# Reordering one block of causal attention on TensorE: both score groups side by side, the two transpose groups around them

## The chip, the cores and the metric

The kernel runs on one core of a Trainium2 chip. The metric is the device time of one execution in microseconds (us). TensorE multiplies matrices and writes to PSUM; VectorE, ScalarE and GpSimd work beside it, each through its own queue in order, and wait for one another by semaphores.

## The reference

A transformer layer on x of shape (4, 1024, 128), all in float32: causal attention with 16 heads of 64, then a mixture of 8 experts (4 chosen for each token) and a shared expert, each behind a layer norm and added to x. Only the attention is touched:

```python
x = layernorm(x)
q, k, v = x @ Wq, x @ Wk, x @ Wv                 # 16 heads of 64
s = q * 64**-0.5 @ k.T                           # (4, 16, 1024, 1024)
p = where(causal_mask, 0, exp(s - max(s)))       # max over the whole row, masked part included
out = (p @ v) / (sum(p) + 1e-8)
x = x + out @ Wo + bo
```

## The kernel before

The 16 heads of a batch are handled in pairs, so there are 4 x 8 = 32 pairs (index `n`). A pair has 8 blocks (index `e`; `block = 8 * n + e`, 256 in all). A block is two steps: one **long** tile of 128 query rows (`k = 0`) and one **short** tile (`k = 1`) of one head. `GROUPS` matches tiles so that the two together always need 9 key tiles: in blocks e = 0 and 1 tiles 7 and 0, in 2 and 3 tiles 4 and 3, in 4 and 5 tiles 6 and 1, in 6 and 7 tiles 5 and 2. Blocks with even `e` work for one head of the pair, odd ones for the other.

What one step goes through, with the queue that does it:

1. TensorE, `scores_of(block, k)`, line 894: three pairs of matmuls (a split of each float32 factor into a high and a low part) write the full score row of 1024 keys to `s_ps[k]`. The two matmuls of a pair use the two halves of the array's rows and start together. The group waits until ScalarE's exponential of the step one block before has read `s_ps[k]` (`exp_done`).
2. VectorE, lines 641 to 658: row maximum over 1024 columns, the mask of the diagonal tile, and one block later the reciprocal of the row sum.
3. ScalarE, `exps`, line 441: exponential of the (tile + 1) x 128 unmasked columns into `probs`, with the row sum.
4. GpSimd, `scale`, line 360: `probs` times the reciprocal.
5. TensorE, `transposes(block, k)`, line 905: (tile + 1) x 2 small transposes of `probs` into the PSUM tile `turned`. It runs two blocks after the scores. There is one `turned`, so each group of transposes waits until ScalarE has copied the one before (`t_taken`).
6. ScalarE, `take_T`, line 450: copies `turned` into `probsT`.
7. TensorE, `values`, line 929: half of the products with v for a finished group of two blocks, into `o_ps`.

Beside these, each block has one `unit`: part of the projection for the next pair (lines 853 and 862, "fill" below), or the output projection of the pair before. It lands in the PSUM bank `m_ps`. ScalarE's `take_unit` copies a fill out, and the next unit waits for that; `take_heads` copies `o_ps`. GpSimd's `split` and then SyncE's DMAs bring the copied queries and keys into the layouts that the next pair's scores read.

The order on each queue is written out by hand. TensorE's loop before:

```python
scores_of(block, 0)
if block >= 2: transposes(block - 2, 0)
scores_of(block, 1)
unit(n, e)
if block >= 4: values((block - 4) // 2, block % 2 == 1)
if block >= 2: transposes(block - 2, 1)
```

Of the kernel before, what the change touches and what calls it, by code (L numbers as in the profile page):

```python
# [19 lines left out]

STEPS = 16
BLOCKS = STEPS // 2
P_SLOTS = 6
LAG_DOWN = 2

# [20 lines left out]
def build(nc, x, Wq, Wkv, Wo, bo, gate_wT, bias, Wg, Wu, Wd, Wg_s, Wu_s, Wd_s, out):  # L46
    B, N, D = x.shape
    INNER = Wq.shape[1]
    DH = 64
    HP = INNER // P  # L50
    PAIRS = B * HP
# [20 lines left out]
    with ctx:  # L72
# [127 lines left out]
        exp_done = sem("exp_done")  # L200
        den_summed = sem("den_summed")
        rden_ready = sem("rden_ready")
        scaled = sem("scaled")
        t_ready = sem("t_ready")
        t_taken = sem("t_taken")
        pv_done = sem("pv_done")
        o_taken = sem("o_taken")
        projected = sem("projected")
# [124 lines left out]
        @block.gpsimd  # L333
        def _(pool):
            nc.gpsimd.memset(ident[:], 0.0)
            nc.gpsimd.memset(later[:], 0.0)
            nc.gpsimd.memset(earlier[:], 1.0).then_inc(consts_set, 1)
            pool.wait_ge(consts_set, 1)
            nc.gpsimd.affine_select(out=ident[:], in_=ident[:], compare_op=ALU.not_equal, fill=1.0,
                                    base=0, pattern=[[-1, P]], channel_multiplier=1)  # L340
            nc.gpsimd.affine_select(out=later[:], in_=later[:], compare_op=ALU.is_ge, fill=MASKED,
                                    base=0, pattern=[[-1, P]], channel_multiplier=1)
            nc.gpsimd.affine_select(out=earlier[:], in_=earlier[:], compare_op=ALU.is_gt, fill=0.0,
                                    base=0, pattern=[[1, E], [-1, E]],
                                    channel_multiplier=0).then_inc(consts_done, 1)

            def add_bo(b):
                pool.wait_ge(normed_ready, 2 * b + 2)
                nc.gpsimd.tensor_tensor(
                    stream[:, b * TB:(b + 1) * TB, :], stream[:, b * TB:(b + 1) * TB, :],  # L350
                    bo_all[:].unsqueeze(1).to_broadcast([P, TB, D]), ALU.add).then_inc(bo_added, 1)

            pool.wait_ge(w_loaded, CONST_LOADS * 16)
            add_bo(0)

            def scale(block, k):
                s = 2 * block + k
                t, pr = tile_of(block, k), probs[s % P_SLOTS]
                pool.wait_ge(rden_ready, block + 1)
                nc.gpsimd.tensor_scalar(pr[:, 0:(t + 1) * P], pr[:, 0:(t + 1) * P],  # L360
                                        rden[:, s % STEPS:s % STEPS + 1], 1.0,
                                        ALU.mult, ALU.mult).then_inc(scaled, 1)

            def split(m, what, c):
                i = PARTS.index((what, c))
                high, rest = (q_high, q_low) if what == "q" else (k_high, k_low)
                pool.wait_ge(wide_ready, (m - 1) * 4 + i + 1)
                nc.gpsimd.tensor_scalar(high[m % 2][:, half(c)], wide[i % 2][:], 1.0, 1.0,
                                        ALU.mult, ALU.mult).then_inc(high_ready, 1)
                pool.wait_ge(high_ready, m * 4 + i + 1)  # L370
                nc.gpsimd.tensor_tensor(rest[m % 2][:, half(c)], wide[i % 2][:],
                                        high[m % 2][:, half(c)].bitcast(F32), ALU.subtract).then_inc(low_ready, 1)

            for n in range(PAIRS):
                for e in range(BLOCKS):
                    for k in range(2):
                        scale(n * BLOCKS + e, k)
                    if UNITS[e][0] in "qk" and n + 1 < PAIRS:
                        split(n + 1, *UNITS[e])
                    if n == 0 and e in (2, 4, 7):  # L380
                        add_bo((2, 4, 7).index(e) + 1)

            def weigh(g, par, j):
                n = g * GT + j
                pool.wait_ge(f_sig, n + 1)
                if j == 0:
                    pool.wait_ge(f_weight, g + 1)
                sg = sig[j % 2][:, 0:EI].rearrange("p (e i) -> p e i", e=E)
                nc.gpsimd.tensor_tensor(sg, sg, weight[par][:, j, :].unsqueeze(2).to_broadcast([P, E, I]),  # L389
                                        ALU.mult).then_inc(f_sigw, 1)  # L390

            def low_T(g, par):

                pool.wait_ge(f_T_taken, g + 1)
                nc.gpsimd.tensor_tensor(ffn_T_low[par], ffn_T[par], ffn_T_high[par].bitcast(F32),
                                        ALU.subtract).then_inc(f_T_low, 1)

            def group(g, par, cur, prev, nxt):
                if not cur and nxt:
                    low_T(g + 1, 1 - par)  # L400
                for j in range(GT):
                    if cur:
                        weigh(g, par, j)
                    if cur and nxt and j == 1:
                        low_T(g + 1, 1 - par)

            all_groups(pool, group)
# [3 lines left out]
        def _(sc):  # L411
# [24 lines left out]
                take_v(0, c, first_bank["v", c])  # L436
            def exps(block, k):
                s, t = 2 * block + k, tile_of(block, k)
                at_least(sc, t_ready, s - P_SLOTS + 1)
                sc.wait_ge(max_ready, s + 1)  # L440
                nc.scalar.activation(probs[s % P_SLOTS][:, 0:(t + 1) * P], s_ps[k][:, 0:(t + 1) * P],  # L441
                                     ACT.Exp, bias=neg_max[:, s % STEPS:s % STEPS + 1],
                                     accum_out=exp_sum[:, s % STEPS:s % STEPS + 1]).then_inc(exp_done, 1)

            def take_T(block, k):
                group, t = block // 2, tile_of(block, k)
                row = GROUPS[group % 4][0] + 1 if k == 0 else 0
                at_least(sc, pv_done, group - 2)
                sc.wait_ge(t_ready, 2 * block + k + 1)
                nc.scalar.copy(  # L450
                    probsT[group % 3][:, row:row + t + 1, block % 2, :].rearrange("p j (r q) -> p r j q", r=2),
                    turned[:, :, 0:(t + 1) * DH].rearrange("p r (j q) -> p r j q", q=DH)).then_inc(t_taken, 1)

            def take_wide(m, what, c):
                i = PARTS.index((what, c))
# [20 lines left out]
            for n in range(PAIRS):  # L476
                for e in range(BLOCKS):
                    block = n * BLOCKS + e
                    if block > 0:
                        exps(block - 1, 1)  # L480
                        take_unit(*divmod(block - 1, BLOCKS))
                    if n > 0 and e % 4 == 0:
                        take_heads(n - 1, e // 4)
                    if block >= 2:
                        take_T(block - 2, 0)
                    exps(block, 0)
                    if block >= 2:
                        take_T(block - 2, 1)
                    if n == PAIRS - 1 and e == 4:
                        sc.wait_ge(w_wide_loaded, 2 * 16)  # L490
                        nc.scalar.copy(w_high[:], w_wide).then_inc(w_high_ready, 1)
            end = PAIRS * BLOCKS
            exps(end - 1, 1)
            take_heads(PAIRS - 1, 0)
            for block in (end - 2, end - 1):
                for k in range(2):
                    take_T(block, k)
            take_heads(PAIRS - 1, 1)
            sc.wait_ge(var_ready, 3)
            nc.scalar.activation(std[:, 0:TILES - TB], var[:, 0:TILES - TB],  # L500
# [334 lines left out]
        def _(pe):  # L835
# [60 lines left out]

            def transposes(block, k):
                slot = (2 * block + k) % P_SLOTS
                pe.wait_ge(scaled, 2 * block + k + 1)
                at_least(pe, t_taken, 2 * block + k)  # L900
                for j in range(tile_of(block, k) + 1):
                    for r in range(2):

                        rows = slice(r * DH, (r + 1) * DH)
                        last = nc.tensor.transpose(turned[:, r, j * DH:(j + 1) * DH],  # L905
                                                   probs[slot][rows, tile_cols(j)], ident[rows, rows])
                last.then_inc(t_ready, 1)

            def values(group, second):
                n, g = divmod(group, 4)  # L910
# [1 line left out]
                every, some = products(g), (slice(middle(g), None) if second else slice(0, middle(g)))  # L912
                buf = probsT[group % 3]
                if not second:
                    pe.wait_ge(t_taken, 4 * group + 4)
                    pe.wait_ge(v_taken, n * 2 + 2)
                    if g % 2 == 0:
                        at_least(pe, o_taken, n * 2 + g // 2)
# [70 lines left out]
            for n in range(PAIRS):  # L989
                for e in range(BLOCKS):  # L990
                    block = n * BLOCKS + e
                    scores_of(block, 0)
                    if block >= 2:
                        transposes(block - 2, 0)
                    scores_of(block, 1)
                    unit(n, e)
                    if block >= 4:
                        values((block - 4) // 2, block % 2 == 1)
                    if block >= 2:
                        transposes(block - 2, 1)  # L1000
            end = PAIRS * BLOCKS
            for block in (end, end + 1):
                for k in range(2):
                    transposes(block - 2, k)
                values((block - 4) // 2, block % 2 == 1)
            pe.wait_ge(added, 2 * PAIRS - 2)
# [121 lines left out]
```

## Time and profile before

| | |
|---|---|
| median of 3 runs | 1336.17 us (1332.76 to 1336.26) |
| the profiled execution | 1334.56 us, span 1332.4 us |
| TensorE busy | 1274.7 us, 96% |
| VectorE, ScalarE, GpSimd busy | 976.3, 899.1, 662.6 us |

The span runs from the first to the last instruction of one execution; some 2 us lie around it. Times in a timeline are counted from the start of the span. The attention blocks take up the span from about 28 to 1158 us. A matmul's start is what the profile records; its end is modelled, so starts are compared below. Weight loads stand apart as PEld.

### The profile page before, as it was taken

Reading aid. Unit: us, or ns where it says so; the run is one execution under the profiler, and the core shown is the slowest. Engines: PE = TensorE matmul, PEld = TensorE weight load, DVE = VectorE, ACT = ScalarE, POOL = GpSimd, SP = SyncE. Lnnn points to the kernel's source line nnn. Section 1 sums busy time; section 2 is a strip of 40 time slices with the busy share of each in tenths; the row PEclk is TensorE's granted clock in tenths of the full one; section 3 lists DMA queues with packets and bytes.
Section 4 is the critical chain, followed back from the end, with each engine's and each line's share of the span. In section 5 each row is a group of like instructions: output and inputs, shape, how many; then the busy total and the mean of one; then the engine's idle time right before and its main releaser. Section 6 shows DMA issues by size and latency. Waiting matters only on the chain.

```text
span 1332.4 us, 36688 instructions
## 1 busy us (share of the span) xinstructions
PE 1274.7 (96%) x14536; PEld 885.8 (66%) x14536; DVE 976.3 (73%) x2077; ACT 899.1 (67%) x1961; POOL 662.6 (50%) x814
## 2 busy tenths in 40 slices
PE   4899999999999999999999999999999999869898
PEld 2566666666666666666666666666666666658787
DVE  5877777777777777777777777777777778768886
ACT  2677777777777777777777777777777777624343
POOL 1665555555555555555555555555555555313222
PEclk8999999999999999999999999999999999969999
DMA  6222121121112222222222121121112222000000
GB/s 186 49 49 49 42 49 45 46 49 43 33 40 49 50 49 49 49 49 49 49 49 49 42 49 45 45 49 43 33 40 50 49 49 65 2 1 9 16 16 25
DMA packets 34341, 59.89 MB, mean 45 GB/s; under 512 B 7104, under 2 KB 17408, under 8 KB 34176
## 3 DMA queue, kind: packets, MB, share of 16 engines
q1 hardware_dynamic: 29952, 55.50, 17.3%
q8 instruction: 115, 1.88, 0.6%
q10 hardware_dynamic: 4224, 2.10, 0.5%
q14 instruction: 50, 0.41, 0.1%
HBM read 5.15 MB, written 2.10 MB: 5 GB/s over the span
## 4 chain that ended last, share of the span: by engine, by line
PE 88%; DVE 6%; issue 2%; ACT 2%; POOL 1%; DMA 1%; SPq 0%; DVEq 0%; ACTq 0%; POOLq 0%
PE s_ps L894 29%; PE o_ps L929 18%; PE turned L905 15%; PE m_ps L862 10%; PE m_ps L853 9%; PE turned L1074 2%; DVE neg_max L641 1%; PE turned L1064 1%; DVE xT L681 1%; DVE stats L600 1%; PE turned L1076 1%; POOL probs L389 1%; ACT probs L441 1%; PE s_ps L1034 1%; PE s_ps L1035 1%
## 5 line engine op out<-in xcount | busy, mean ns | idle before, releaser
L641 DVE TENSOR_REDUCE neg_max<-s_ps 128x1 f32<-128x1024 f32 x512 | 621.4, 1214 | 296.6 <-PE s_ps L894 296.5
L360 POOL TENSOR_SCALAR probs<-probs,rden 128x1024 f32<-128x1024 f32 (+7 forms) x512 | 376.4, 748 | 513.1 <-DVE rden L658 513.1
L450 ACT COPY probsT<-turned 128x1024 f32<-128x1024 f32 (+7 forms) x512 | 330.1, 645 | 263.8 <-PE turned L905 260.6
L441 ACT ACTIVATE probs<-s_ps,neg_max 128x1024 f32<-128x1024 f32 (+7 forms) x512 | 382.6, 747 | 48.7 <-DVE s_ps L647 41.9
L905 PEld LDWEIGHTS turned<-ident,probs 64*128 64x128 f32 x4608 | 192.6, 138 | 154.8 <-issue 108.3
L929 PE MATMUL o_ps<-probsT,v 128*64 128x128 f32 (+1 forms) x3456 | 295.0, 309 | 0.0
L929 PEld LDWEIGHTS o_ps<-probsT,v 128*64 128x64 f32 x3456 | 212.8, 137 | 95.1 <-issue 63.6
L905 PE MATMUL turned<-ident,probs 64*128 64x64 f32 x4608 | 249.6, 231 | 7.7 <-ACT probsT L450 2.8
L894 PE MATMUL s_ps<-k_high,q_high 64*128 64x512 f32 x512 | 246.6, 482 | 10.7 <-DMA k_low_swap<-k_low 7.9
L894 PE MATMUL s_ps<-k_high_swap,q_high_swap 64*128 64x512 f32 x512 | 246.9, 482 | 3.1 <-ACT probs L441 3.1
L894 PE MATMUL s_ps<-k_low,q_high 64*128 64x512 f32 x512 | 202.5, 395 | 0.0
L894 PE MATMUL s_ps<-k_low_swap,q_high_swap 64*128 64x512 f32 x512 | 202.0, 395 | 0.0
L894 PE MATMUL s_ps<-k_high_swap,q_low_swap 64*128 64x512 f32 x512 | 201.3, 393 | 0.0
L894 PE MATMUL s_ps<-k_high,q_low 64*128 64x512 f32 x512 | 200.7, 392 | 0.0
L647 DVE TENSOR_TENSOR s_ps<-s_ps,later 128x128 f32<-128x128 f32 x512 | 153.3, 299 | 8.9
L853 PE MATMUL m_ps<-xT,wqk 128*64 128x512 f32 x496 | 134.7, 621 | 0.0
L894 PEld LDWEIGHTS s_ps<-k_high,q_high 64*128 64x128 f32 x512 | 100.3, 196 | 17.1 <-issue 8.2
L894 PEld LDWEIGHTS s_ps<-k_high_swap,q_high_swap 64*128 64x128 f32 x512 | 100.4, 196 | 4.1 <-ACT probs L441 3.7
L441 ACT ACTIVATION_READ_ACCUMULATOR probs<-s_ps,neg_max 128x1 f32 x512 | 102.5, 200 | 0.0
L894 PEld LDWEIGHTS s_ps<-k_low,q_high 64*128 64x128 f32 x512 | 94.8, 185 | 10.2
L894 PEld LDWEIGHTS s_ps<-k_low_swap,q_high_swap 64*128 64x128 f32 x512 | 94.8, 185 | 9.1
L894 PEld LDWEIGHTS s_ps<-k_high,q_low 64*128 64x128 f32 x512 | 96.4, 188 | 0.1
(130 smaller groups left out, 1524.4 us busy)
## 6 DMA issues: line engine op xcount, KB each, us to landing
q_high_swap<-q_high SPq DMA_DIRECT2D x64, 256.0 KB, 3.4
q_low_swap<-q_low SPq DMA_DIRECT2D x64, 256.0 KB, 4.3
k_high_swap<-k_high SPq DMA_DIRECT2D x64, 128.0 KB, 2.2
k_low_swap<-k_low SPq DMA_DIRECT2D x64, 128.0 KB, 2.3
stream<-in_L_attn_x SPq DMA_DIRECT2D x4, 512.0 KB, 5.8
out<-wqk ACTq DMA_DIRECT2D x8, 256.0 KB, 2.3
wo<-in_L_attn_Wo SPq DMA_DIRECT2D x1, 512.0 KB, 6.7
wqk<-in_L_attn_Wq SPq DMA_DIRECT2D x1, 448.0 KB, 6.5
```

What stands on the lines that cost most here:

```text
L360: nc.gpsimd.tensor_scalar(pr[:, 0:(t + 1) * P], pr[:, 0:(t + 1) * P], rden[:, s % STEPS:s % STEPS + 1], 1.0, ALU.mult, ALU.mult).then_inc( ...
L389: nc.gpsimd.tensor_tensor(sg, sg, weight[par][:, j, :].unsqueeze(2).to_broadcast([P, E, I]), ALU.mult).then_inc(f_sigw, 1)
L441: nc.scalar.activation(probs[s % P_SLOTS][:, 0:(t + 1) * P], s_ps[k][:, 0:(t + 1) * P], ACT.Exp, bias=neg_max[:, s % STEPS:s % STEPS + 1], ...
L450: nc.scalar.copy(probsT[group % 3][:, row:row + t + 1, block % 2, :].rearrange("p j (r q) -> p r j q", r=2), turned[:, :, 0:(t + 1) * DH]. ...
L641: nc.vector.tensor_reduce(neg_max[:, s % STEPS:s % STEPS + 1], s_ps[k][:], AX.X, ALU.max, negate=True)\
L647: nc.vector.tensor_tensor(diagonal, diagonal, later[:], ALU.add).then_inc(max_ready, 1)
L853: last = nc.tensor.matmul(m_ps[rows, :], w[:, cols], xT[:, first:first + HALF], start=True, stop=True)
L862: last = nc.tensor.matmul(bank[rows, tile_cols(j)], four[:, j * P + a * DH:j * P + (a + 1) * DH], by, start=True, stop=True)
L894: last = nc.tensor.matmul(s_ps[slot][:, half(c)], qs, ks, start=(k == 0), stop=(k == 2))
L905: last = nc.tensor.transpose(turned[:, r, j * DH:(j + 1) * DH], probs[slot][rows, tile_cols(j)], ident[rows, rows])
L929: last = nc.tensor.matmul(o_ps[h * DH:(h + 1) * DH, :].rearrange("p (t q) -> p t q", q=P)[:, places, :], v[n % 2][:, j, h * DH:(h + 1) * D ...
L1074: nc.tensor.matmul(t_ps[1][:, 0:P], actT[k][:, tile_cols(b)], wd[:, b, :], start=(b == 0), stop=False)
```

## The change

TensorE's order in a block becomes: short transposes of two blocks before, both score groups, long transposes of two blocks before, unit, products with the values. ScalarE's order is laid out again to match, GpSimd scales the short tile first, and the semaphores `scaled`, `t_ready` and `t_taken` become one for long and one for short tiles, since a step's number no longer gives the order. No arithmetic is added or removed.

```diff
+FIRST_T, SECOND_T = 1, 0
 ...
-                at_least(sc, t_ready, s - P_SLOTS + 1)
+                at_least(sc, t_ready[k], block - P_SLOTS // 2 + 1)
 ...
@@ GpSimd
-                    for k in range(2):
+                    for k in (FIRST_T, SECOND_T):
                         scale(n * BLOCKS + e, k)
 ...
@@ ScalarE
                     block = n * BLOCKS + e
-                    if block > 0:
-                        exps(block - 1, 1)
-                        take_unit(*divmod(block - 1, BLOCKS))
-                    if n > 0 and e % 4 == 0:
-                        take_heads(n - 1, e // 4)
                     if block >= 2:
-                        take_T(block - 2, 0)
+                        take_T(block - 2, SECOND_T)
                     exps(block, 0)
-                    if block >= 2:
-                        take_T(block - 2, 1)
+                    exps(block, 1)
+                    if block >= 1:
+                        take_T(block - 1, FIRST_T)
+                    take_unit(n, e)
+                    if e == 7:
+                        take_heads(n, 0)
+                    elif n > 0 and e == 3:
+                        take_heads(n - 1, 1)
 ...
@@ TensorE
             def transposes(block, k):
                 slot = (2 * block + k) % P_SLOTS
-                pe.wait_ge(scaled, 2 * block + k + 1)
-                at_least(pe, t_taken, 2 * block + k)
+                pe.wait_ge(scaled[k], block + 1)
+                if k == FIRST_T:
+                    at_least(pe, t_taken[SECOND_T], block)
+                else:
+                    pe.wait_ge(t_taken[FIRST_T], block + 1)
 ...
                     block = n * BLOCKS + e
+                    if block >= 2:
+                        transposes(block - 2, FIRST_T)
                     scores_of(block, 0)
+                    scores_of(block, 1)
                     if block >= 2:
-                        transposes(block - 2, 0)
-                    scores_of(block, 1)
+                        transposes(block - 2, SECOND_T)
                     unit(n, e)
                     if block >= 4:
                         values((block - 4) // 2, block % 2 == 1)
-                    if block >= 2:
-                        transposes(block - 2, 1)
```

On TensorE a block in the middle of the program (e = 5) reads as follows before; the rows named `s_ps` are scores, `turned` transposes, `m_ps` the unit, `o_ps` products with the values, and left-out rows are the other matmuls of a score group:

```order
L894 MATMUL s_ps<-k_low,q_high 128x512
L905 MATMUL turned<-ident,probs 128x64 x10
L894 MATMUL s_ps<-k_high_swap,q_high_swap 128x512
...
L894 MATMUL s_ps<-k_low,q_high 128x512
L862 MATMUL m_ps<-wv,xT 64x128 x8
L929 MATMUL o_ps<-probsT,v 64x128 x8
L905 MATMUL turned<-ident,probs 128x64 x8
```

The same block after the change:

```order
L910 MATMUL turned<-ident,probs 128x64 x8
L896 MATMUL s_ps<-k_high_swap,q_high_swap 128x512
...
L896 MATMUL s_ps<-k_low,q_high 128x512
L896 MATMUL s_ps<-k_high_swap,q_high_swap 128x512
...
L896 MATMUL s_ps<-k_low,q_high 128x512
L910 MATMUL turned<-ident,probs 128x64 x10
L864 MATMUL m_ps<-wv,xT 64x128 x8
L935 MATMUL o_ps<-probsT,v 64x128 x8
```

The long transposes have moved from between the score groups to between them and the unit, the short ones from the end of the block to its start.

On ScalarE, at the start of a pair (blocks e = 0 and 1; `probs` is the exponential, `probsT` the copy of transposes, `wide` the copy of the unit), before:

```order
L450 COPY probsT<-turned 128x2x6x64
L441 ACTIVATE probs,exp_sum<-s_ps,neg_max 128x1024
L450 COPY probsT<-turned 128x2x3x64
L441 ACTIVATE probs,exp_sum<-s_ps,neg_max 128x128
L458 ACTIVATE wide<-m_ps 128x512
L450 COPY probsT<-turned 128x2x6x64
```

and after:

```order
L453 COPY probsT<-turned 128x2x6x64
L444 ACTIVATE probs,exp_sum<-s_ps,neg_max 128x1024
L444 ACTIVATE probs,exp_sum<-s_ps,neg_max 128x128
L453 COPY probsT<-turned 128x2x3x64
L461 ACTIVATE wide<-m_ps 128x512
L453 COPY probsT<-turned 128x2x6x64
```

The copy of the short transposes no longer stands between a block's two exponentials but behind both, and the copy of the unit stands behind it.

## Rows read from the trace of the kernel before

**Rows 1.** The page, part 1: busy time, share of span, instructions.
```profile
PE 1274.7 (96%) x14536; PEld 885.8 (66%) x14536; DVE 976.3 (73%) x2077; ACT 899.1 (67%) x1961; POOL 662.6 (50%) x814
```

**Rows 2.** Waits of the whole span: total us, times, longest.
```profile
PEld s_ps L894 <- ACT probs L441: 11.4, 39, 1.6
```

**Rows 3.** Timeline of TensorE, block e = 1: start, us, instruction, count.
```profile
600.12 0.47 PE L894 MATMUL s_ps<-k_high_swap,q_high_swap 64*128 64x512 f32 x1
...
601.03 0.59 PE L905 MATMUL turned<-ident,probs 64*128 64x64 f32 x12
601.40 0.47 PE L894 MATMUL s_ps<-k_high_swap,q_high_swap 64*128 64x512 f32 x1
...
602.31 1.08 PE L853 MATMUL m_ps<-xT,wqk 128*64 128x512 f32 x4
...
604.19 0.40 PE L905 MATMUL turned<-ident,probs 64*128 64x64 f32 x6
604.39 0.47 PE L894 MATMUL s_ps<-k_high,q_high 64*128 64x512 f32 x1
```

**Rows 4.** Timeline of ScalarE and VectorE, same block; [idle before <- releaser].
```profile
600.41 0.48 ACT L450 COPY probsT<-turned 128x384 f32<-128x384 f32 x1 [0.93 <-PE turned L905]
...
600.79 0.37 ACT L441 ACTIVATE probs<-s_ps,neg_max 128x128 f32<-128x128 f32 x1
...
601.14 0.60 ACT L458 ACTIVATE wide<-m_ps 128x512 f32<-128x512 f32 x1
...
601.71 0.80 ACT L450 COPY probsT<-turned 128x768 f32<-128x768 f32 x1
...
602.76 1.12 ACT L441 ACTIVATE probs<-s_ps,neg_max 128x1024 f32<-128x1024 f32 x1 [0.25 <-DVE s_ps L647]
...
603.77 0.19 ACT L441 ACTIVATION_READ_ACCUMULATOR probs<-s_ps,neg_max 128x1 f32 x1
603.88 0.30 DVE L647 TENSOR_TENSOR s_ps<-s_ps,later 128x128 f32<-128x128 f32 x1
```

**Rows 5.** Timeline, end of block e = 7: ScalarE's exponential, then TensorE's short scores.
```profile
592.44 0.20 ACT L441 ACTIVATION_READ_ACCUMULATOR probs<-s_ps,neg_max 128x1 f32 x1
...
592.69 0.50 PE L894 MATMUL s_ps<-k_high_swap,q_high_swap 64*128 64x512 f32 x1
```

**Rows 6.** Timeline of TensorE: the next pair's first and last block.
```profile
595.63 0.48 PE L894 MATMUL s_ps<-k_high,q_high 64*128 64x512 f32 x1
...
596.18 0.40 PE L894 MATMUL s_ps<-k_low,q_high 64*128 64x512 f32 x1
...
596.44 0.59 PE L905 MATMUL turned<-ident,probs 64*128 64x64 f32 x12
...
597.82 0.65 PE L853 MATMUL m_ps<-xT,wqk 128*64 128x512 f32 x2
...
626.66 0.47 PE L894 MATMUL s_ps<-k_high_swap,q_high_swap 64*128 64x512 f32 x1
...
628.85 1.09 PE L862 MATMUL m_ps<-wo,heads 128*64 128x128 f32 x16
...
630.88 0.48 PE L894 MATMUL s_ps<-k_high,q_high 64*128 64x512 f32 x1
```

**Rows 7.** Timeline of TensorE, the program's second block, without transposes yet.
```profile
33.20 0.50 PE L894 MATMUL s_ps<-k_high_swap,q_high_swap 64*128 64x512 f32 x1
...
34.00 0.39 PE L894 MATMUL s_ps<-k_high,q_high 64*128 64x512 f32 x1
...
34.46 0.39 PE L894 MATMUL s_ps<-k_low,q_high 64*128 64x512 f32 x1
...
34.80 1.08 PE L853 MATMUL m_ps<-xT,wqk 128*64 128x512 f32 x4
```

**Rows 8.** Timeline of TensorE behind the last block of attention.
```profile
1164.12 0.40 PE L905 MATMUL turned<-ident,probs 64*128 64x64 f32 x6 [1.04 <-ACT probsT L450]
1164.45 1.09 PE L929 MATMUL o_ps<-probsT,v 128*64 128x128 f32 x12
```

More of the change, by code:

```diff
@@ L202, in build @@
         rden_ready = sem("rden_ready")
-        scaled = sem("scaled")
-        t_ready = sem("t_ready")
-        t_taken = sem("t_taken")
+        scaled = [sem("scaled_long"), sem("scaled_short")]
+        t_ready = [sem("t_ready_long"), sem("t_ready_short")]
+        t_taken = [sem("t_taken_long"), sem("t_taken_short")]
         pv_done = sem("pv_done")
@@ L361, in scale @@
                                         rden[:, s % STEPS:s % STEPS + 1], 1.0,
-                                        ALU.mult, ALU.mult).then_inc(scaled, 1)
+                                        ALU.mult, ALU.mult).then_inc(scaled[k], 1)
             def split(m, what, c):
@@ L448, in take_T @@
                 at_least(sc, pv_done, group - 2)
-                sc.wait_ge(t_ready, 2 * block + k + 1)
+                sc.wait_ge(t_ready[k], block + 1)
                 nc.scalar.copy(
                     probsT[group % 3][:, row:row + t + 1, block % 2, :].rearrange("p j (r q) -> p r j q", r=2),
-                    turned[:, :, 0:(t + 1) * DH].rearrange("p r (j q) -> p r j q", q=DH)).then_inc(t_taken, 1)
+                    turned[:, :, 0:(t + 1) * DH].rearrange("p r (j q) -> p r j q", q=DH)).then_inc(t_taken[k], 1)
             def take_wide(m, what, c):
@@ L492, in _ @@
             end = PAIRS * BLOCKS
[L493 to L497, printed above, removed]
+            take_T(end - 2, SECOND_T)
+            take_T(end - 1, FIRST_T)
+            take_T(end - 1, SECOND_T)
             take_heads(PAIRS - 1, 1)
@@ L906, in transposes @@
                                                    probs[slot][rows, tile_cols(j)], ident[rows, rows])
-                last.then_inc(t_ready, 1)
+                last.then_inc(t_ready[k], 1)
             def values(group, second):
@@ L914, in values @@
                 if not second:
-                    pe.wait_ge(t_taken, 4 * group + 4)
+                    for taken in t_taken:
+                        pe.wait_ge(taken, 2 * group + 2)
                     pe.wait_ge(v_taken, n * 2 + 2)
@@ L998, in _ @@
                         values((block - 4) // 2, block % 2 == 1)
-                    if block >= 2:
-                        transposes(block - 2, 1)
             end = PAIRS * BLOCKS
             for block in (end, end + 1):
-                for k in range(2):
+                for k in (FIRST_T, SECOND_T):
                     transposes(block - 2, k)
```

## The prediction

> **What bounds the kernel now.** I read the page first: TensorE is busy for 96% of the span, no other engine for more than 73% [rows 1]. A busy TensorE need not be a full one, so the list of waits came next. It gives the scores only 11.4 us of waiting for the exponentials [rows 2], and no wait on TensorE in the blocks comes to much more. That says where to look: not at long idle stretches but at the spacing of starts, in the timeline.
>
> There a block is a fixed train. From the first score to the next block's first score the eight blocks of one pair take 630.88 - 595.63 = 35.25 us [rows 6], 4.41 each. The stretch that the change rebuilds runs from a block's first score to its unit: scores, long transposes, scores. It takes 2.19 us in block e = 0 and 2.19 in e = 7 [rows 6]; all eight are 2.19, 2.18, 2.31, 2.18, 2.19, 2.29, 2.35, 2.19, together 17.88. The rest (unit, values, short transposes) is 35.25 - 17.88 = 17.37 per pair.
>
> Two waits hide in that stretch. In e = 1 the long transposes start 0.91 us after the scores, 0.14 behind the end of the copy of the short ones (600.41 + 0.48 = 600.89) [rows 3, 4]; where that copy is early they start after 0.81 [rows 6]. And where the transposes are early, the short scores wait for the exponential: its sum ends at 592.64 and the scores start at 592.69 [rows 5]. So before the change TensorE is held, in turn, by the short copy and by the short exponential, each sitting in ScalarE's queue between other work.
>
> **The change, part by part.** It adds and removes no operation; each queue does the same work in another order.
>
> *Scores next to scores.* The second block of the program has no transposes yet, so there the trace already shows the new sequence. Score group after score group: first matmuls at 33.20 and 34.00, the last pair at 34.46 [rows 7]. That is 1.26 us from the first to the last pair of both groups.
>
> *Scores to long transposes.* The shortest spacing from a last score pair to a transpose is 596.44 - 596.18 = 0.26 [rows 6]. I take that, since the wait for the short copy goes: the short transposes now stand ahead of both score groups, some 1.5 us before the long ones, and their copy has that long.
>
> *The long transposes.* From first transpose to the next score, 12 take 0.37 and 6 take 0.20 [rows 3], so 0.028 each: 0.31 for 10, 0.43 for 14, 0.49 for 16.
>
> *Long transposes to unit.* This pair does not occur before the change. The nearest row is behind the loop, where six transposes are followed by products with the values, which have the unit's tile shape (128 rows by 64 columns): 0.33 [rows 8] against 0.20 in front of scores, so 0.13 more, call it 0.12 since these six had just been waited for. Bounds: nothing (as in front of scores), or the wait that a score group shows in front of a unit, 34.80 - 34.46 = 0.34 behind its last start [rows 7]; the row here is about 0.15 behind the last transpose's start (six of 0.028 in the 0.33), so that bound is 0.19 more. I take 0.12.
>
> *New stretch:* 1.26 + 0.26 + transposes + 0.12. With 12, 16, 10 and 14 transposes it is 2.01, 2.13, 1.95 and 2.07, each twice in a pair: 16.32. TensorE alone saves 17.88 - 16.32 = 1.56 us per pair. The short transposes go from the block's end to the next one's start; in TensorE's train values are still followed by short transposes and those by scores, so this costs nothing.
>
> *Moves on ScalarE.* The long transposes now start 1.52 us into the block instead of 0.8 to 0.9, so their copy is later, and the long exponential sits behind that copy, as it did before. This makes a loop: scores, long transposes, copy, long exponential, next block's scores. In e = 1: 1.52 to the transposes; 0.68 more to the copy (601.71 - 601.03); the copy takes 0.80, of which the next exponential overlaps 0.10 (600.79 against 600.89); the exponential with its sum 1.20 (602.76 to 603.96) [rows 3, 4]; 0.05 to the scores [rows 5]. Sum 4.15. TensorE alone would need 2.01 + 1.88 (unit and values, 602.31 to 604.19 [rows 3]) + 0.09 (the two short transposes that come next there: 0.37 less ten of 0.028) = 3.98. So e = 1 loses 0.17 of the gain to this loop. In the other blocks the transposes, copy and exponential together are shorter or the products longer, and TensorE stays the slower of the two by 0.1 or less in several of them: the cover is thin.
>
> *Other moves, costed at nothing.* The short copy and the unit's copy move behind both exponentials. The next unit and the long transposes wait for them. VectorE finishes the mask of the short tile 4.06 us after its block's first score (604.18 against 600.12 [rows 3, 4]); the short exponential takes 0.37 for 128 columns and, at the slope up to 1.12 for 1024 [rows 4], 0.69 for 512, with 0.2 more for its sum and start. With a block of 4.2 it therefore ends 0.4 to 0.75 into the next one, the short copy (up to 0.5) by 1.25, the unit's copy (0.60 [rows 4]) by 1.8; long transposes come at 1.52, the unit at about 2.0. If this cover goes, every microsecond late is a microsecond on TensorE. GpSimd's split and SyncE's swap transfers follow the unit's copy, so they start a few tenths of a microsecond later at most; the first scores of the next pair need them more than two blocks on. GpSimd is busy for half of the span [rows 1], and scaling the short tile first serves the transposes that now come first. VectorE's order does not change.
>
> **The sum.** 1.56 - 0.17 = 1.39 us per pair, for 31 pairs 43.1. In the last pair most units are empty, so TensorE has slack and the loop of 4.15 a block decides there; I allow 1 us for what that gives back. From the profiled execution (1334.56 us, span 1332.4, 2.2 around it, 1.6 under the median of the runs shown): 1334.6 - 42 = 1292 us, 3.2% less.
>
> **Rivals.**
>
> *The turn from transposes to unit is dear.* With 0.19 more on each, eight times a pair is 1.52; the loop's 0.17 then disappears behind it, so the saving falls to 1.56 - 1.52 = 0.04 a pair: 1333 us, no change that can be told. Half of it gives about 1313. For it: a score group in front of a unit does show that gap. Against it: the only direct row has 0.15 behind the last start, and a transpose streams 64 columns, a score 512.
>
> Here the Trainium skill speaks against the change: "TensorEngine Tiling (Array Packing)", section Tiling Modes, Key Properties, says that going from one tiling mode to another drains TensorE. By that rule the old order has five turns a block and the new one four, and the new turn from transposes to unit would not be cheap. [...]
>
> *The turn is free.* Then up to 0.12 more in each of seven blocks (e = 1 is held by the loop): 26 us at the most, about 1268.
>
> *Slower: ScalarE's queue takes over.* The unit's copy now stands between the short copy and the long copy. If the exponentials slip so far that this 0.60 [rows 4] falls into the loop, the six blocks with a fill take some 4.15 + 0.60 = 4.75 and a pair 6 x 4.75 + 2 x 4.2 = 36.9 us, 1.65 more than now: 1386 us. It decides once the loop's mean exceeds 4.41, 0.26 more than the 4.15 above. For it: the loop has only 0.1 to 0.3 of slack. Against it: the unit's matmuls are done a block earlier, and by the times above its copy ends 0.4 before the long transposes can be copied (1.52 + 0.68).
>
> **How the numbers follow.** The forecast has 0.76, the dear turn 0.12 (a third of that at its full price, without a visible change), the free turn 0.08, ScalarE's queue 0.04. The range for 8 in 10 goes from 1273, most of the way to the free turn, to 1312, half of the dear turn. A measurement of this kernel tells about 0.3% from no change: faster 0.92, within 0.3% 0.05, slower 0.03, since some of the slipped queue would only eat the gain.
>
> **What the new profile would show.** Right: 0.80 us from first long to first short score in every block; long transposes 1.5 us into the block; about 0.15 from last transpose to unit; a pair in about 33.9 us; the scores held by the long exponential behind e = 1 and hardly elsewhere. Wrong: a unit that starts 0.3 or more behind the last transpose; scores or units named as waiting for ScalarE in most blocks; a block of over 4.4.

## The result

The changed kernel takes 1285.3 us (median of 4 runs, 1284.96 to 1285.98) against 1334.47 for the kernel before: a ratio of 0.9633, 95% interval 0.9613 to 0.9653, so 49 us or 3.7% less. The forecast was 1292 (1273 to 1312). The profiled execution has a span of 1282.8 us, 49.6 less than before. One run of the kernel before, beside experiments 2, 4 and 6, took 2734.66 us; it counts in no ratio and no median below.

The page and the list of waits after answer to [rows 1] and [rows 2]:

```profile
PE 1231.7 (96%) x14536; PEld 917.3 (72%) x14536; DVE 975.8 (76%) x2077; ACT 897.5 (70%) x1961; POOL 661.8 (52%) x814
```

```profile
PEld s_ps L896 <- ACT probs L444: 37.3, 137, 0.8
```

TensorE is as "busy" as before, 96%, in a span that is 49.6 us shorter. The share of busy time did not show that anything could be had; the share of the weight loads (PEld) moved, from 66% to 72%. The named wait of scores for exponentials even grew, from 11.4 us to 37.3.

The timeline of TensorE in block e = 1, as in [rows 3]:

```profile
576.52 0.47 PE L896 MATMUL s_ps<-k_high_swap,q_high_swap 64*128 64x512 f32 x1
...
576.84 0.38 PE L896 MATMUL s_ps<-k_high_swap,q_low_swap 64*128 64x512 f32 x1
...
577.29 0.39 PE L896 MATMUL s_ps<-k_high_swap,q_high_swap 64*128 64x512 f32 x1
...
577.53 0.39 PE L896 MATMUL s_ps<-k_high_swap,q_low_swap 64*128 64x512 f32 x1
...
577.77 0.39 PE L896 MATMUL s_ps<-k_low,q_high 64*128 64x512 f32 x1
577.99 0.54 PE L910 MATMUL turned<-ident,probs 64*128 64x64 f32 x12
578.46 1.08 PE L855 MATMUL m_ps<-xT,wqk 128*64 128x512 f32 x4
...
580.34 0.28 PE L910 MATMUL turned<-ident,probs 64*128 64x64 f32 x2
580.58 0.49 PE L896 MATMUL s_ps<-k_high,q_high 64*128 64x512 f32 x1
```

Long to short scores take 0.77, those to the long transposes 0.70, twelve transposes to the unit 0.47: 1.94 us from first score to unit, where it was 2.19. The two short transposes in front of the next block take 0.24 to the scores, and two need 0.09 when nothing waits (first experiment below). What they wait for stands on ScalarE in the same block:

```profile
578.62 0.80 ACT L453 COPY probsT<-turned 128x768 f32<-128x768 f32 x1 [0.83 <-PE turned L910]
579.32 1.12 ACT L444 ACTIVATE probs<-s_ps,neg_max 128x1024 f32<-128x1024 f32 x1
580.32 0.20 ACT L444 ACTIVATION_READ_ACCUMULATOR probs<-s_ps,neg_max 128x1 f32 x1
```

The long exponential's sum ends at 580.52, the scores start at 580.58. Counted round: 1.47 to the transposes, 0.63 to the copy, 0.70 to the exponential, 1.20 for it, 0.06 to the scores, 4.06 in all. That is the loop that the prediction put at 4.15.

Where the gain lies shows from four starts on TensorE: the first scores of blocks 8, 248 and 255 and the last but one output projection, after and then before:

```profile
66.54 0.46 PE L896 MATMUL s_ps<-k_high,q_high 64*128 64x512 f32 x1
...
1077.91 0.46 PE L896 MATMUL s_ps<-k_high,q_high 64*128 64x512 f32 x1
...
1106.82 0.50 PE L896 MATMUL s_ps<-k_high_swap,q_high_swap 64*128 64x512 f32 x1 [0.45 <-ACT probs L444]
...
1116.49 1.04 PE L864 MATMUL m_ps<-wo,heads 128*64 128x128 f32 x16
```

```profile
66.94 0.46 PE L894 MATMUL s_ps<-k_high,q_high 64*128 64x512 f32 x1
...
1124.70 0.48 PE L894 MATMUL s_ps<-k_high,q_high 64*128 64x512 f32 x1
...
1152.66 0.47 PE L894 MATMUL s_ps<-k_high_swap,q_high_swap 64*128 64x512 f32 x1
...
1165.37 1.04 PE L862 MATMUL m_ps<-wo,heads 128*64 128x128 f32 x16
```

The 30 pairs between blocks 8 and 248 took 1057.8 us and now take 1011.4: 46.4 us, 1.55 a pair. The stretch from block 248 to that projection took 40.7 us and now takes 38.6, although the seven blocks up to 255 became slower (27.96 before, 28.91 after).

### The profile page after: what moved, and what is told of

It is laid out like the page before. It is cut to its first block, busy times and chain, and to the rows that moved or that the text cites. A ratio compares the mean times of both kernels' runs of the same rounds, so it can differ in the third digit from the quotient of the medians.

```text
span 1282.8 us, 36752 instructions
## 1 busy us (share of the span) xinstructions
PE 1231.7 (96%) x14536; PEld 917.3 (72%) x14536; DVE 975.8 (76%) x2077; ACT 897.5 (70%) x1961; POOL 661.8 (52%) x814
## 3 DMA queue, kind: packets, MB, share of 16 engines
HBM read 5.15 MB, written 2.10 MB: 6 GB/s over the span
## 4 chain that ended last, share of the span: by engine, by line
PE 88%; DVE 6%; ACT 2%; issue 2%; POOL 1%; DMA 1%; SPq 0%; DVEq 0%; POOLq 0%; ACTq 0%
PE s_ps L896 30%; PE o_ps L935 19%; PE turned L910 14%; PE m_ps L864 10%; PE m_ps L855 10%; PE turned L1080 2%; PE turned L1070 1%; DVE neg_max L643 1%; DVE xT L683 1%; PE turned L1082 1%; POOL probs L392 1%; PE s_ps L1040 1%; PE s_ps L1041 1%; PE s_ps L1042 1%; DVE stats L602 1%
## 5 line engine op out<-in xcount | busy, mean ns | idle before, releaser
L363 POOL TENSOR_SCALAR probs<-probs,rden 128x128 f32<-128x128 f32 (+7 forms) x512 | 375.1, 745 | 466.5 <-DVE rden L660 466.5
L453 ACT COPY probsT<-turned 128x128 f32<-128x128 f32 (+7 forms) x512 | 325.1, 635 | 206.9 <-PE turned L910 205.9
L910 PEld LDWEIGHTS turned<-ident,probs 64*128 64x128 f32 x4608 | 204.4, 138 | 109.1 <-issue 70.2
L910 PE MATMUL turned<-ident,probs 64*128 64x64 f32 x4608 | 239.2, 227 | 4.6 <-POOL probs L363 2.8
L896 PE MATMUL s_ps<-k_high,q_high 64*128 64x512 f32 x512 | 232.8, 455 | 8.9 <-DMA k_low_swap<-k_low 7.2
L896 PE MATMUL s_ps<-k_high_swap,q_high_swap 64*128 64x512 f32 x512 | 233.0, 455 | 0.8 <-ACT probs L444 0.6
L896 PEld LDWEIGHTS s_ps<-k_high,q_high 64*128 64x128 f32 x512 | 97.5, 190 | 41.6 <-ACT probs L444 28.0
L896 PEld LDWEIGHTS s_ps<-k_high_swap,q_high_swap 64*128 64x128 f32 x512 | 97.5, 190 | 13.5 <-ACT probs L444 9.3
L896 PEld LDWEIGHTS s_ps<-k_high_swap,q_low_swap 64*128 64x128 f32 x512 | 96.0, 188 | 3.4
```

The source lines that it names most:

```text
L453: nc.scalar.copy(probsT[group % 3][:, row:row + t + 1, block % 2, :].rearrange("p j (r q) -> p r j q", r=2), turned[:, :, 0:(t + 1) * DH]. ...
L896: last = nc.tensor.matmul(s_ps[slot][:, half(c)], qs, ks, start=(k == 0), stop=(k == 2))
```

## The experiments

A pair's time below is the mean of 27 pairs, from the first scores of blocks 24 and 240 in the profiled execution. For the kernel before it is 35.27 us, after the change 33.71. The kernel before ran beside the experiments at 1334.54 us (1, 3 and 5) and 1334.3 us (2, 4 and 6; medians). The question is which of two things gained the 1.55 us: fewer turns between kinds of matmul, or fewer waits for ScalarE.

### 1. Both orders with ScalarE's work cut

The same edit in the kernel before and in the changed one (`probs` and `probsT` are zeroed once by GpSimd at the start):

```diff
-nc.scalar.activation(probs[s % P_SLOTS][:, 0:(t + 1) * P], s_ps[k][:, 0:(t + 1) * P],
+nc.scalar.activation(probs[s % P_SLOTS][:, 0:P], s_ps[k][:, 0:P],
...
-    probsT[group % 3][:, row:row + t + 1, block % 2, :].rearrange(...),
-    turned[:, :, 0:(t + 1) * DH].rearrange(...))
+    probsT[group % 3][:, row:row + 1, block % 2, :].rearrange(...),
+    turned[:, :, 0:DH].rearrange(...))
```

For the kernel before:

> The kernel before, with ScalarE's work cut: each exponential reads only the first 128 columns of its scores and each copy of transposes moves only the first key tile (the rest of probs and probsT is zeroed once at the start, so the output is not the reference's). TensorE's instructions and order are untouched, so this is the train before without waits for ScalarE. Theory (the change gains by two things, fewer turns between kinds of matmul, and fewer waits for ScalarE): from the shortest spacings of the profile before, the stretch from first score to unit is 2.05, 2.17, 1.99 and 2.11 us, twice each, 16.64 a pair instead of 17.88, so a pair takes 34.0 us instead of 35.26 and the kernel about 1295 us. Rival 1 (all of the gain is waits for ScalarE): this is as fast as the changed kernel under the same cut, about 1265. Rival 2 (all of the gain is turns): nothing moves, 1334.

For the changed kernel:

> The changed kernel with the same cut of ScalarE's work (first 128 columns in each exponential, first key tile in each copy; not the reference's output). Theory: the spacings that the changed kernel shows where nothing waits (0.78 from long to short scores, 0.69 to the long transposes, 0.40 to 0.59 from those to the unit) make 15.70 a pair and the pair 33.07 us instead of 33.71: about 1265 us, some 30 us under the kernel before with the same cut. What that difference of about 30 us is, is turns alone. Rival 1: no difference between the two cut kernels. Rival 2: the difference is all 49 us.

Measured: 1287.8 us before (ratio 0.9648, 0.9631 to 0.9665), 1277.5 after (0.9573, 0.9556 to 0.9589). The pair is 33.63 and 33.28. Both include some 6 us for the zeroing, which was not hidden: the first scores start at 33.6 and 34.1 us instead of 27.5 and 27.8. TensorE's train in e = 1 without waits, first of the kernel before, then of the changed one:

```profile
581.82 0.47 PE L901 MATMUL s_ps<-k_high_swap,q_high_swap 64*128 64x512 f32 x1
...
582.60 0.53 PE L912 MATMUL turned<-ident,probs 64*128 64x64 f32 x12
582.94 0.48 PE L901 MATMUL s_ps<-k_high_swap,q_high_swap 64*128 64x512 f32 x1
...
583.26 0.39 PE L901 MATMUL s_ps<-k_high_swap,q_low_swap 64*128 64x512 f32 x1
...
583.82 1.08 PE L860 MATMUL m_ps<-xT,wqk 128*64 128x512 f32 x4
```

```profile
575.99 0.47 PE L903 MATMUL s_ps<-k_high_swap,q_high_swap 64*128 64x512 f32 x1
...
576.77 0.39 PE L903 MATMUL s_ps<-k_high_swap,q_high_swap 64*128 64x512 f32 x1
...
577.01 0.38 PE L903 MATMUL s_ps<-k_high_swap,q_low_swap 64*128 64x512 f32 x1
...
577.46 0.53 PE L917 MATMUL turned<-ident,probs 64*128 64x64 f32 x12
577.92 1.08 PE L862 MATMUL m_ps<-xT,wqk 128*64 128x512 f32 x4
...
579.80 0.28 PE L917 MATMUL turned<-ident,probs 64*128 64x64 f32 x2
579.89 0.48 PE L903 MATMUL s_ps<-k_high,q_high 64*128 64x512 f32 x1
```

The stretch is 2.00 against 1.93 us. Between the two cut kernels lie 0.35 us a pair and 10 us in all, a third of what I had expected. The old order loses 35.27 - 33.63 = 1.64 us a pair to ScalarE, the new one at least 33.71 - 33.28 = 0.43.

"At least", because the changed kernel's cut train still waits. Its list of waits has

```profile
PEld s_ps L903 <- ACT probs L451: 21.5, 74, 0.9
```

and the timelines say where: VectorE's maximum and mask are not cut, and in front of e = 2 and e = 6 the short exponential starts 0.09 to 0.10 us behind the short tile's mask and the short scores follow it within 0.08 (means of 27 pairs). The kernel before shows no such wait under the cut: there the short scores come 0.14 or more behind the exponential. How much this hides is seen in experiment 6, whose kernel does all of ScalarE's work in the same order of kinds of matmul in 33.12 us a pair, 0.16 less than the cut one. Against that train the turns are worth 33.63 - 33.12 = 0.51 us a pair, some 16 us, and the old order's 1.64 of waits shrink to 33.71 - 33.12 = 0.59. So of the gain of 1.55 about a third is turns and two thirds, 1.05, are waits. Rival 1 (waits alone) does not hold: already 10 us between the two cut kernels are well outside both intervals. Rival 2 (turns alone) falls.

The turns have a place, too. Behind transposes the short scores' second pair of matmuls comes 0.32 us after their first (582.94 to 583.26), behind scores 0.24 (576.77 to 577.01). The new order has one score group fewer behind transposes in each block.

### 2. Which of ScalarE's works held the kernel before

The two halves of that edit, one at a time, in the kernel before. Copies cut:

> The kernel before with only ScalarE's copies of the transposes cut to the first key tile (exponentials whole; probs and probsT zeroed once at the start, which cost the two kernels cut before some 6 us; not the reference's output). Both cuts together took the pair from 35.26 to 33.63 us. Theory (of those 1.63 us the wait of the long transposes for the short copy is the larger part): in the profile before, the long transposes start 0.12 late in e = 1 and 2 and 0.23 late in e = 5 and 6, 0.72 us a pair; that goes, the short scores' waits for the exponential (0.5 a pair: e = 0, 3, 4, 7) stay: a pair of about 34.5 us, 1317 us. Rival (the exponential is what holds TensorE): under 0.2 us a pair, 1335.

Exponentials cut:

> The kernel before with only ScalarE's exponentials cut to the first 128 columns (copies whole; zeroed as in the other cut kernels; not the reference's output). Theory: the short scores' waits go (0.5 us a pair), the long transposes' waits for the short copy stay: a pair of about 34.8 us, 1325 us. Rival (the exponential is what holds TensorE): most of the 1.63 us, about 1292.

Measured: 1302.6 us and 34.07 a pair with the copies cut, 1324.6 and 34.73 with the exponentials cut (ratios 0.976, 0.9744 to 0.9775, and 0.9926, 0.991 to 0.9942). The copies were the larger part, 1.20 us a pair, more than the 0.72 read off the profile. With them cut, the long transposes start 0.77 us a pair sooner (means of 27 pairs), which is that reading; the other 0.43 comes between them and the unit, where the short scores wait for an exponential that itself stands behind a copy in ScalarE's queue. No run cuts the long copies and the short ones apart. The exponentials' 0.54 agrees with the 0.5 expected; the two parts together exceed the 1.64 of both cuts by 0.10, so they overlap a little.

GpSimd is no rival, although the list of waits before names it with more than the scores' 11.4 us:

```profile
PEld turned L905 <- POOL probs L360: 45.6, 185, 0.7
```

This is idle time of the weight loads. In every block GpSimd ends the scaling of the long tile 1.3 us or more before its transposes start (means for each e), and the short copy ends last. That GpSimd now scales the short tile first was not tested by itself.

### 3. The changed kernel with the short copy put back between the exponentials

```diff
                     exps(block, 0)
-                    exps(block, 1)
                     if block >= 1:
                         take_T(block - 1, FIRST_T)
+                    exps(block, 1)
```

> The changed kernel with one part of ScalarE's order put back: the copy of the short transposes stands between the long and the short exponential, as before the change. TensorE's order is the new one. Theory: the short transposes run at the end of the values, about 4.0 us into the block, so their copy holds the short exponential back to about 4.8 to 5.0, and the short scores of the next block, due at about 4.98, wait until 5.3 to 5.8: 0.4 us a block on the mean, about 1395 us, slower than the kernel before. Rival (TensorE's order alone makes the gain and ScalarE has room): within 1% of 1285.

Measured: 1419.0 us (1.0634, 1.0612 to 1.0657), 38.02 a pair, worse than the kernel before. ScalarE's timeline from e = 4 into e = 5, and TensorE's short scores of e = 5:

```profile
661.79 0.20 ACT L444 ACTIVATION_READ_ACCUMULATOR probs<-s_ps,neg_max 128x1 f32 x1
662.80 0.59 ACT L453 COPY probsT<-turned 128x512 f32<-128x512 f32 x1 [0.81 <-PE turned L910]
663.28 0.48 ACT L444 ACTIVATE probs<-s_ps,neg_max 128x256 f32<-128x256 f32 x1
663.65 0.20 ACT L444 ACTIVATION_READ_ACCUMULATOR probs<-s_ps,neg_max 128x1 f32 x1
```

```profile
662.51 0.47 PE L896 MATMUL s_ps<-k_high_swap,q_high_swap 64*128 64x512 f32 x1
...
663.91 0.49 PE L896 MATMUL s_ps<-k_high_swap,q_high_swap 64*128 64x512 f32 x1 [0.46 <-ACT probs L444]
```

ScalarE idles 0.81 us behind its long exponential, until the short transposes are there, with the short exponential queued behind the copy. The short scores come 1.40 us behind the long ones instead of 0.78. A block loses 0.54 us on the mean, where 0.4 was expected. With this one copy in its old place TensorE's new order is a loss; the rival is out.

### 4. The changed kernel with the unit ahead of the long transposes

```diff
                     scores_of(block, 1)
+                    unit(n, e)
                     if block >= 2:
                         transposes(block - 2, SECOND_T)
-                    unit(n, e)
```

> The changed kernel with the unit between the short scores and the long transposes, so that these start 1.0 us later in each block. Theory (the loop of scores, long transposes, copy, long exponential and next scores lies at 3.9 to 4.15 us a block, just under TensorE's train): the loop becomes the bound in every block, 4.9 to 5.15 us, about 1500 us. Rival (TensorE's train alone sets the time): the one further turn of some 0.1 to 0.2 us a block, 1310 to 1335.

Measured: 1528.4 us (1.1454, 1.1433 to 1.1476), 41.60 a pair, 5.20 a block, a little above the 4.9 to 5.15 expected. The loop on both engines, e = 1:

```profile
701.86 0.80 ACT L453 COPY probsT<-turned 128x768 f32<-128x768 f32 x1 [2.12 <-PE turned L910]
702.55 1.12 ACT L444 ACTIVATE probs<-s_ps,neg_max 128x1024 f32<-128x1024 f32 x1
703.56 0.20 ACT L444 ACTIVATION_READ_ACCUMULATOR probs<-s_ps,neg_max 128x1 f32 x1
```

```profile
701.17 0.59 PE L910 MATMUL turned<-ident,probs 64*128 64x64 f32 x12
...
703.81 0.50 PE L896 MATMUL s_ps<-k_high,q_high 64*128 64x512 f32 x1 [0.74 <-ACT probs L444]
```

The copy starts 0.69 behind the transposes, the exponential 0.69 later, its sum ends 1.21 later at 703.76, and the scores follow at once. The work is the same and TensorE idles. The cover under the long transposes is as thin as the prediction had it: the transposes come 1.1 us later, and a block takes 5.20 us instead of 4.21.

### 5. The changed kernel with a shorter row maximum

```diff
-s_ps[k][:], AX.X, ALU.max
+s_ps[k][:, 0:(tile_of(block, k) + 1) * P], AX.X, ALU.max
```

> The changed kernel with VectorE's row maximum taken over the unmasked key tiles only (up to the diagonal one) instead of the whole row: the subtracted maximum differs from the reference's, the quotient only by the 1e-8 in it. Theory: what still holds TensorE in the changed kernel is in part the short exponential, which starts 0.09 behind the short tile's mask, 4.16 us into the block; a maximum of 128 to 512 columns frees it at the end of the long exponential, about 3.97. The waits of the short scores (0.43 us a pair: e = 0, 2, 3, 4, 6) then mostly go, the loop of e = 1 (0.16) stays: 12 us less, about 1273. Rival (the short scores wait because ScalarE is full): no change, 1285.

Measured: 1274.6 us (0.9545, 0.953 to 0.956), 33.32 a pair, 0.39 less than the changed kernel; 0.43 was expected. VectorE is busy for 748.4 us instead of 975.8, and the scores' wait for exponentials, 37.3 us after the change, is nearly gone:

```profile
PEld s_ps L896 <- ACT probs L444: 3.7, 8, 0.8
```

So most of what the change left behind in the short scores hung on VectorE, though TensorE's list of waits names ScalarE alone: maximum, mask, short exponential, scores. ScalarE has the same 1961 instructions (882.2 us busy, 897.5 before this edit), so the rival falls.

### 6. The short tile first

On top of the shorter maximum, the short tile goes ahead on TensorE, VectorE and ScalarE (the counts that the waits use follow that order):

```diff
-                    scores_of(block, 0)
-                    scores_of(block, 1)
+                    scores_of(block, 1)
+                    scores_of(block, 0)
...
+                    exps(block, 1)
                     if block >= 2:
                         take_T(block - 2, SECOND_T)
                     exps(block, 0)
-                    exps(block, 1)
```

> The changed kernel with the row maximum over the unmasked key tiles only (so the subtracted maximum differs from the reference's), and the short tile ahead of the long one: short scores, long scores; short maximum and mask, then long; on ScalarE short exponential, long copy, long exponential, short copy, unit's copy. The long exponential then has 0.78 us more until its scores come round, and the loop of e = 1 no longer holds. Theory (what is left over the bare train of 33.07 us a pair are ScalarE's waits): the 0.25 us a pair that the kernel with the shorter maximum (33.32 a pair, 1274.6 us) still has mostly goes, about 1267 us. Rival (what is left is TensorE's own): 1274.

Measured: 1265.1 us (0.9484, 0.9469 to 0.9498), 33.12 a pair, and 5.2% under the kernel before: the fastest version here. TensorE in e = 1:

```profile
567.23 0.48 PE L899 MATMUL s_ps<-k_high_swap,q_high_swap 64*128 64x512 f32 x1
...
571.04 0.28 PE L913 MATMUL turned<-ident,probs 64*128 64x64 f32 x2
571.12 0.47 PE L899 MATMUL s_ps<-k_high,q_high 64*128 64x512 f32 x1
```

The two short transposes take 0.08 to the scores again, and the block is 3.89 us where the changed kernel has 4.06. It is the bare train that e = 1 shows in the first experiment (575.99 to 579.89: 3.90), with all of ScalarE's work done.

## Why the prediction held, step by step

- **What bounds the kernel.** Right: the spacing of starts and two hidden waits, on the short copy and on the short exponential. Experiment 2 shows both, and that the copies were the larger part. Not right is that no named wait on TensorE comes to much more than 11.4 us: the list has 45.6 for GpSimd, which experiment 2 explains.
- **Scores next to scores** (1.26 from the first to the last pair): 577.77 - 576.52 = 1.25. **Scores to long transposes** (0.26): 0.22. The 0.26 was not the shortest spacing before the change and not a free one: in that block the short copy ended at 596.29, 0.15 before the transposes, just as in e = 1, and in e = 3 of the same pair it is 0.23 (609.45 to 609.68). **Transposes to unit** (0.12 more than in front of scores): 0.47 for twelve against 0.34 in front of scores where nothing waits, 0.13. The dear turn did not occur and the free one neither; the row behind the loop [rows 8] was the right one to take. (The free turn's 26 us would have given 1266, not 1268.)
- **The new stretch** summed to 16.32 a pair and came out smaller: in e = 1 it is 1.94, where 2.01 was forecast. Here the sum was 0.05 too high from scores to transposes and some 0.02 in the transposes, a block.
- **The turns by the rule of the Trainium skill.** The prediction counted five in the old order and four in the new. That count takes scores and transposes for two tile shapes. The rows give both as `64*128` (active rows and columns of the array), and unit and products as `128*64`. So the shape changes twice a block in either order, and the rule speaks for neither. What the new order saves stands in experiment 1: the step to the second pair of scores.
- **The loop in e = 1** costs what was said: 0.15 us at the next scores (0.17), as the loop (4.06 for 4.15) and the bare train beside it (3.90 for 3.98) are both shorter by nearly the same. It goes in experiment 6 and in the cut kernels. ScalarE's queue did not take over: the loop is 4.06, under the 4.41 at which it would have cost the whole gain.
- **The short exponential** was costed at nothing, since its cover reached to 0.75 of the 0.78 us that it has. That was too kind, and it is the weak step of the prediction: scores were to be held hardly anywhere but behind e = 1, and waits for ScalarE are named in 131 of the 256 blocks, most in e = 0, 3, 4 and 6. I had counted with blocks of 4.2, and e = 5 is only 3.92 long; its short exponential ends 0.79 us into e = 6, where the short scores come after 0.84. Experiment 5, which hastens it, wins 0.39 us a pair.
- **The sum:** 1.39 a pair was forecast, 1.55 measured. That these lie so close is in part luck: two misses of opposite sign offset each other. TensorE alone saves 35.27 - 33.12 = 2.15 a pair (the train of experiment 6), not 1.56, since each new stretch without waits is some 0.07 shorter than the sum had it (in e = 1 1.94, not 2.01). Of that, waits take back 0.59, not 0.17: the loop in e = 1 and, with 0.43, mostly the short exponential. The last pair did lose about 1 us. What the sum had no term for is the drain behind the last block: from block 255 to the end of the span it was 179.7 us (1332.4 less the 1152.66 of its first score) and is 176.0. TensorE keeps its clock there: over five microseconds the granted clock was 0.71 on the mean before, so partly at the lower level of 1.2 GHz, and is 1.00, 2.4 GHz, after, as the windows of each profile show (busy time of TensorE, weight loads, VectorE, ScalarE and GpSimd, then the clock, DMA's share and GB/s). Before the fall TensorE had waited 0.61 and 1.17 us for copies; after the change one wait of 1.06 there was followed by no fall in the window. In that stretch a half group of sixteen products took 2.33 us up to the next transposes (1159.94 to 1162.27) and takes 1.24 (1112.69 to 1113.93). That is 1.1 of the 3.7 us. Another 1.0 are waits of transposes for copies: the timeline names 0.61, 1.17 and 1.04 us behind block 255's scores before, 1.06 and 0.72 after. The rest, and why the clock holds, no run isolates.

```profile
1160.00:1165.00 5.00, 3.96 (x45) 3.08 (x46) 0.31 (x2) 1.66 (x3) 0.10 (x1) 0.71 0.00 0
```

```profile
1111.00:1116.00 5.00, 3.23 (x58) 2.58 (x56) 2.56 (x10) 3.06 (x7) 1.51 (x3) 1.00 0.00 0
```

What the prediction did not say is how the gain divides. Its steps open with the matmuls side by side, and a reader could take that for the main thing. Experiments 1 and 6 put it at about a third: the turns give 10 to 16 us, the shorter waits for ScalarE most of the rest.

## What to carry to other kernels

A TensorE that is 96% busy by the profile can still stand in line: compare the spacing of starts of the same sequence where it waits and where it does not, and cut the suspected engine's work to see the bare train, then look whether the cut train still waits for another engine. When an order on one queue changes, lay out the queues that answer it in the same step; one copy left in its old place turned a gain of 49 us into a loss of 84. In a loop over several in-order queues, add up each chain that comes back to the same point, since the next one may lie within a tenth of a microsecond of the bound.

## What the runs showed of the hardware

A score group pays for its start when its weights are not loaded ahead. In block e = 6 of the changed kernel the short scores were held, and the step to their second pair is 0.34 us; in e = 1, where they were not held, it is 0.24 (577.29 to 577.53). So here the wait costs 0.10 us more than its own length. The timelines of the weight loads and of the matmuls of the changed kernel:

```profile
577.06 0.18 PEld L896 LDWEIGHTS s_ps<-k_high_swap,q_high_swap 64*128 64x128 f32 x1
...
597.28 0.19 PEld L896 LDWEIGHTS s_ps<-k_high,q_high 64*128 64x128 f32 x1
...
598.16 0.18 PEld L896 LDWEIGHTS s_ps<-k_high,q_high 64*128 64x128 f32 x1 [0.34 <-ACT probs L444]
```

```profile
597.32 0.47 PE L896 MATMUL s_ps<-k_high,q_high 64*128 64x512 f32 x1
...
598.16 0.49 PE L896 MATMUL s_ps<-k_high,q_high 64*128 64x512 f32 x1
...
598.50 0.39 PE L896 MATMUL s_ps<-k_high,q_low 64*128 64x512 f32 x1
```

In e = 1 the first weights of the short scores load at 577.06, 0.23 ahead of their matmul; in e = 6 they load only at 598.16, with it. Long scores stand behind transposes, and there, without any wait, the first weights load only 0.04 ahead (597.28 for 597.32); the step of the long scores is 0.31 in e = 6 (597.32 to 597.63) and 0.32 in e = 1 (576.52 to 576.84). That the late load makes the longer step fits all of these, but no run moves the load alone.

And a turn from one kind of matmul to another shows a gap in front of it only where the tile shape changes. Transposes and scores have the same shape, `64*128`, and two transposes take 0.08 to 0.09 us to the scores: no gap. From transposes to the unit, `64*128` to `128*64`, the turn costs 0.13. The Trainium skill, "TensorEngine Tiling (Array Packing)", section Tiling Modes, Key Properties, has every change of mode drain TensorE. The trace agrees, with the 0.13 beside it, if the rows and columns that a matmul's row names are taken for the mode.
